# Causal attention on one core: masks over the diagonal tiles only, buffers cleared one by one on two engines, and the plasticity tables made a stage earlier

### Which function is being tuned?

```
qkv = x @ Wqkv_w + Wqkv_b                      # 16 heads of 8 dimensions
scores = einsum('bhid,bhjd->bhij', q, k) * scale
causal_mask = triu(full((L, L), -10000.0), 1)  # L = 256
attn = softmax(scores + causal_mask, axis=-1)
y_softmax = einsum('bhij,bhjd->bhid', attn, v)
retention = 1.0 - sigmoid(Lambda_raw)
state = retention * state + Gamma * hebbian    # one step per token
y_t = einsum('bhij,bhj->bhi', W_static + state, q_t)
alpha = sigmoid(gelu(x @ gate_w1 + gate_b1) @ gate_w2 + gate_b2)
y = alpha * y_softmax + (1.0 - alpha) * y_stp
return y @ out_w + out_b
```

### What was edited?

1. In form A a mask product is added only to the two diagonal tiles (quarters 0 and 3 of the 128x512 tile), 256 columns where there were 512; in form B only to the tile of queries that meets the diagonal, again 2 x 128 columns for 2 x 256. The tiles that are wholly masked get their -10000 from row 64 of K and Q (`FULL`): 125 in the second half of the keys, -80 in the first half of the queries. The other half tile needs nothing.
2. K and Q are cleared buffer by buffer, each with semaphores of its own. VectorE clears buffer 0 of K, GpSimd the rest, and GpSimd sets row 64 and rows 96 to 98 afterwards. V is not cleared. A load waits only for its own buffer, and TensorE for the rows of that buffer. SP stores the maxima of unit 0 ahead of the load of unit 2.
3. The tables of the mix are made in the value stage: by GpSimd beside its work, by ScalarE and VectorE at the end of their lists.

```diff
@@ value_stage
                 over_pairs(act, B, unit)
+                mw.squash_on_act(act)
+
+            @block.gpsimd
+            def _(pool):
+                mw.build_on_pool(pool)
...
                 over_pairs(dve, B, unit)
+                mw.spread_on_dve(dve)
@@ attention_stage, SP
-                sp.wait_ge(zeroed, 3)
...
-                    if not early(n, LOADS):
+                    if early(n, LOADS):
+                        sp.wait_ge(K_zeroed, v + 1)
+                        sp.wait_ge(Q_zeroed, v + 1)
+                    else:
...
-                for v in range(LOADS - 1):
-                    load_ahead(v, v, 0)
+                load_ahead(0, 0, 0)
+                load_ahead(1, 1, 0)
                 put_maxima(0, 0)
+                load_ahead(2, 2, 0)
@@ attention_stage, GpSimd
-                pool.memset(K[:, :, :, :], 1.0).then_inc(zeroed, 1)
-                pool.memset(Q[:, :, :, :], 0.0).then_inc(zeroed, 1)
-                pool.memset(V[:, :, :, :, :], 0.0).then_inc(zeroed, 1)
+                def clear_queries(v):
+                    pool.memset(Q[:, v, :, :], 0.0).then_inc(Q_zeroed, 1)
+
+                def clear_keys(v):
+                    pool.memset(K[0:MROW, v, :, :], 0.0).then_inc(K_zeroed, 1)
+
+                def set_rows(v):
+                    pool.wait_ge(K_zeroed, v + 1)
+                    pool.memset(K[FULL:FULL + 1, v, :, P:L], BIG_B).then_inc(rows_set, 1)
+                    pool.wait_ge(rows_set, 3 * v + 1)
+                    pool.memset(Q[FULL:FULL + 1, v, :, 0:P], BIG_A).then_inc(rows_set, 1)
+                    pool.wait_ge(rows_set, 3 * v + 2)
+                    pool.memset(K[MROW:KR, v, :, :], 1.0).then_inc(rows_set, 1)
+                    pool.wait_ge(rows_set, 3 * v + 3)
+
+                clear_queries(0)
+                pool.wait_ge(Q_zeroed, 1)
...
+                pool.wait_ge(ones_set, 2)
+                set_rows(0)
+                for v in range(1, LOADS):
+                    clear_queries(v)
+                    pool.wait_ge(Q_zeroed, v + 1)
+                    clear_keys(v)
+                    set_rows(v)
@@ attention_stage, TensorE
                     if i == 0:
+                        if early(n, LOADS):
+                            pe.wait_ge(rows_set, 3 * n + 3)
                         pe.wait_ge(K_loaded[v], loads * 16 * K_DMAS)
...
-                        pe.matmul(sa[:, i % 2, :], scaled[:, :], maskA[:, :, :].rearrange("p s t -> p (s t)"),
+                        quarters = sa[:, i % 2, :].rearrange("p (q t) -> p q t", t=P)
+                        pe.matmul(quarters[:, 0:4:3, :], scaled[:, :], above[:, :].unsqueeze(1).to_broadcast([P, 2, P]),
...
-                            pe.matmul(sb_[:, c0(u, c), 2 * x:2 * x + 2, :], scaled[:, :],
-                                      maskB[:, t, :].unsqueeze(1).to_broadcast([P, 2, L]),
+                            pe.matmul(sb_[:, c0(u, c), 2 * x:2 * x + 2, t * P:(t + 1) * P], scaled[:, :],
+                                      below[:, :].unsqueeze(1).to_broadcast([P, 2, P]),
...
-                pe.wait_ge(zeroed, 3)
-                if causal or clip:
-                    pe.wait_ge(masks_ready, 8 if causal else 3)
+                pe.wait_ge(masks_ready, 6)
@@ attention_stage, VectorE
+                dve.memset(K[0:MROW, 0, :, :], 0.0).then_inc(K_zeroed, 1)
@@ MixWeights: the tables wve, gw2e, bks, gb2n, leak, retain, keep, same, select, wstat move here from mix_stage
+    def squash_on_act(self, act):
+        act.wait_ge(self.fetched, 16 * self.COUNT)
+        act.activation(self.leak[:, :], self.lam[:, :], ACT.Sigmoid).then_inc(self.squashed, 1)
+
+    def spread_on_dve(self, dve):
...
+        dve.wait_ge(self.prepared, 4 + self.C // L + 2 * HD)
@@ mix_stage, ScalarE
-                act.activation(leak[:, :], lam[:, :], ACT.Sigmoid).then_inc(lam_squashed, 1)
-                act.wait_ge(prepared, 4)
```

More of the change, by code:

```diff
@@ L612, in attention_stage @@
     PAIRS = [(0, 0), (1, 0), (2, 0), (0, 1), (1, 1), (0, 2)]
+    FULL = 64
     MROW = 96
@@ L647, in attention_stage @@
         if causal:
-            maskA = st.sb("maskA", [P, 2, L], BF16)
-            maskB = st.sb("maskB", [P, 2, L], BF16)
+            above = st.sb("above", [P, P], BF16)
+            below = st.sb("below", [P, P], BF16)
             scaled = st.sb("scaled", [P, P], BF16)
@@ L1613 @@
     COUNT = 12 + 3 * HD
+    C = 512
     def __init__(self, nc, st, t):
@@ L1631, in __init__ @@
         self.bo = st.sb("bo", [P, P])
-        self.fetched = st.sem("fetched")
+        self.wve = st.sb("wve", [P, HD, P])
+        self.bks = st.sb("bks", [P, 1])
+        self.leak = st.sb("leak", [P, HD])
+        self.retain = st.sb("retain", [P, HD])
+        self.keep = st.sb("keep", [P, HD, self.C])
+        self.same = st.sb("same", [P, P])
+        self.select = st.sb("select", [P, HD, P])
+        self.wstat = st.sb("wstat", [P, P])
+        self.gw2e = st.sb("gw2e", [D // 2, P])
+        self.gb2n = st.sb("gb2n", [P, 1])
+        self.fetched = st.sem("fetched")
+        self.built = st.sem("built")
+        self.squashed = st.sem("squashed")
+        self.retained = st.sem("retained")
+        self.kept = st.sem("kept")
+        self.prepared = st.sem("prepared")
     def fetch(self, sp):
@@ L1649, in fetch, with build_on_pool @@
                     sp.dma_start(dst[:, i:i + 1], src[:, i, :].unsqueeze(2)).then_inc(self.fetched, 16)
+    def build_on_pool(self, pool):
+        same = self.same
+        pool.memset(same[:, :], 1.0).then_inc(self.built, 1)
+        pool.memset(self.select[:, :, :], 0.0).then_inc(self.built, 1)
+        pool.wait_ge(self.built, 2)
+        sv = same[:, :].rearrange("p (h c) -> p h c", h=H)
+        pool.affine_select(out=sv, in_=sv, compare_op=ALU.is_ge, fill=0.0, base=0,
+                           pattern=[[-HD, H], [0, HD]], channel_multiplier=1).then_inc(self.built, 1)
+        pool.wait_ge(self.built, 3)
+        pool.affine_select(out=sv, in_=sv, compare_op=ALU.is_ge, fill=0.0, base=HD - 1,
+                           pattern=[[HD, H], [0, HD]], channel_multiplier=-1).then_inc(self.built, 1)
@@ L1735, in _ @@
             def _(pool):
-                pool.memset(same[:, :], 1.0).then_inc(built, 1)
-                pool.memset(select[:, :, :], 0.0).then_inc(built, 1)
-                pool.wait_ge(built, 2)
-                sv = same[:, :].rearrange("p (h c) -> p h c", h=H)
-                pool.affine_select(out=sv, in_=sv, compare_op=ALU.is_ge, fill=0.0, base=0,
-                                   pattern=[[-HD, H], [0, HD]], channel_multiplier=1).then_inc(built, 1)
-                pool.wait_ge(built, 3)
-                pool.affine_select(out=sv, in_=sv, compare_op=ALU.is_ge, fill=0.0, base=HD - 1,
-                                   pattern=[[HD, H], [0, HD]], channel_multiplier=-1).then_inc(built, 1)
                 for g in range(STEPS):
```

96 lines of the change are left out of this document (38 added, 58 removed).

### What did one profiled run look like?

One profiled execution on the slowest core, in us unless ns is written; L12 is line 12 of the kernel. 1 busy time (PEld: TensorE's weight loads), 2 busy tenths in 40 slices (PEclk: granted clock), 3 DMA queues, 4 the chain that ended last, 5 costly groups with the idle time before them and its releaser, 6 DMA issues. The chain is left out here.

```text
span 6650.4 us, 131603 instructions
## 1 busy us (share of the span) xinstructions
PE 5404.1 (81%) x46329; PEld 2876.5 (43%) x46375; DVE 4733.9 (71%) x8638; ACT 3033.4 (46%) x4565; POOL 2130.6 (32%) x2655
## 2 busy tenths in 40 slices
PE   3588766888888759965879999996667899999769
PEld 2243343222222234433558888885535233333234
DVE  6466966999999664458557777754455999999654
ACT  0233234777777612232424444432214677777522
POOL 0101535777777610022155555532206000000000
PEclk6899977999999979988988888876778999999879
DMA  2221054222222210012443343332118222222200
GB/s 67 44 45 21 8 176 151 58 60 59 59 59 60 56 31 1 0 40 98 149 131 113 114 123 110 114 91 69 44 32 272 58 67 67 64 65 65 60 12 13
DMA packets 739188, 487.08 MB, mean 73 GB/s; under 512 B 510936, under 2 KB 672449, under 8 KB 733057
## 3 DMA queue, kind: packets, MB, share of 16 engines
q1 hardware_dynamic: 738688, 480.04, 25.5%
HBM read 282.34 MB, written 196.37 MB: 72 GB/s over the span
## 5 line engine op out<-in xcount | busy, mean ns | idle before, releaser
L1271 POOL TENSOR_SCALAR c0a_prob<-c0a_raised 128x1024 f32<-128x1024 f32 (+1 forms) x832 | 864.7, 1039 | 360.2 <-ACT c0a_raised L1507 328.5
L1507 ACT ACTIVATE c0a_raised<-c0a_sb 128x1024 f32<-128x1024 f32 (+1 forms) x832 | 836.3, 1025 | 313.3 <-PE c0a_sb L1318 310.1
L1507 ACT ACTIVATE c1a_prob<-c1a_sb 128x1024 f32<-128x1024 f32 (+1 forms) x832 | 828.4, 1029 | 200.9 <-PE c1a_sb L1318 197.1
L1395 DVE TENSOR_REDUCE c1a_pmax<-c1a_sa 128x2 f32<-128x802 f32 (+1 forms) x704 | 698.3, 992 | 64.3 <-PE c1a_sa L1286 61.7
L1395 DVE TENSOR_REDUCE c0a_pmax<-c0a_sa 128x2 f32<-128x802 f32 (+1 forms) x704 | 697.0, 990 | 52.4 <-PE c0a_sa L1286 49.5
L1286 PE MATMUL c0a_sa<-c0a_K,c0a_Q 48*128 48x401 bf16 (+1 forms) x2048 | 469.5, 348 | 183.3 <-DVE c0a_pmax L1395 107.1
L1286 PE MATMUL c1a_sa<-c1a_K,c1a_Q 48*128 48x401 bf16 (+1 forms) x2048 | 464.7, 345 | 104.3 <-DVE c1a_pmax L1395 46.1
L1337 PE MATMUL c0a_pv<-c0a_prob,c0a_V 128*9 128x256 f32 x6656 | 522.5, 385 | 4.7 <-POOL c0a_prob L1271 4.1
L1337 PE MATMUL c1a_pv<-c1a_prob,c1a_V 128*9 128x256 f32 x6656 | 517.9, 382 | 0.9 <-issue 0.5
L1286 PEld LDWEIGHTS c0a_sa<-c0a_K,c0a_Q 48*128 48x128 bf16 x2048 | 128.2, 93 | 668.4 <-DVE c0a_pmax L1395 357.7
L3110 PE MATMUL dd_lb<-dd_src 64*128 64x128 f32 (+1 forms) x3584 | 356.5, 345 | 40.3 <-DVE dd_AB L3301 16.5
(11 more groups left out here) (608 smaller groups left out, 11009.2 us busy)
## 6 DMA issues: line engine op xcount, KB each, us to landing
dd_src<-unit_in SPq DMA_DIRECT2D x32, 1024.0 KB, 8.0
k_ctx<-c0k_parts SPq DMA_DIRECT2D x16, 1200.8 KB, 6.1
c0a_K<-k_ctx SPq DMA_DIRECT2D x128, 150.1 KB
k_ctx<-c1k_parts SPq DMA_DIRECT2D x16, 1200.8 KB, 6.1
c1a_K<-k_ctx SPq DMA_DIRECT2D x128, 150.1 KB
unit_in<-ds_raw SPq DMA_DIRECT2D x32, 512.0 KB, 2.6
unit_v<-ds_vs SPq DMA_DIRECT2D x32, 512.0 KB, 2.6
unit_in<-dp_res SPq DMA_DIRECT2D x32, 512.0 KB, 2.9
```

What stands on the lines that cost most here:

```text
L1271: pool.tensor_scalar(prob[0:r, in_ring(v, c), :, :, :], raised[0:r, in_ring(v, c), :, :, :], 1.0, math.exp(-FLOOR), ALU.min, ALU.max).then ...
L1395: dve.tensor_reduce(pmax[:, u, :, 2 * pr + s, k], sa2[:, :, 0:w], AX.X, ALU.max).then_inc(a_reduced, 1)
L1507: act.activation(dst[0:r, in_ring(v, c), :, :, :], sb_[0:r, in_both(v, c), :, :, :], ACT.Exp).then_inc(b_exp, 1)
```

### What were the times without the change?

| | us |
|---|---|
| median of 3 runs | 6656.17 (6647.71 to 6657.78) |
| the profiled execution | 6652.13 |
| its span | 6650.4 |
| TensorE busy in the span | 5404.1 (81%) |
| VectorE busy | 4733.9 (71%) |
| ScalarE busy | 3033.4 (46%) |
| GpSimd busy | 2130.6 (32%) |

### Did it help?

Run time went down by 1.0%.

The changed kernel takes 6589.48 us in the median of four runs (6582.13 to 6591.34), the kernel before on the same chip 6655.76 (four runs, 6647.71 to 6657.78): ratio 0.9898, 95% interval 0.9884 to 0.9912. 6589 us were forecast. The profiled executions took 6591.34 and 6652.13 us, 60.8 apart.

What follows compares the result with a forecast made beforehand. Bounds: in s0 a TensorE loop with VectorE's reductions, chunks 4 and 5 by reduce, transpose, split and DMA, a serial start; VectorE in m0. 35 + 1.3 + 21.7 + 4.9 = 62.9 us off 6652.1 gave 6589; range 6572 to 6612.

Steps and rivals of the forecast that it cites:

- The masks, 35 us: Steady s0 units: half-width masks save 0.107 us each where TensorE sets the pace, 2.5 us a unit over 14 units.
- Worth nothing, by place: In s0, three a0 masks (covered by the reduction) and four masks of chunks 4 and 5 (covered by waiting) gain nothing.
- The wait for the maxima at 2 us: End of each s0 unit: TensorE's wait for the maxima's DMA grows by 0.43 us, to about 2 us.
- The last unit, 1.3 us: Last unit of s0: it has no form A, so its 12 narrower masks gain 1.3 us.
- The end of v0, 3.9 us lost: Tables added behind v0's work on VectorE start s0 at 170.8 instead of 166.87 us, 3.9 us lost (2.5 to 6).
- The start of s0: Clearing buffer by buffer lets load 0 go early: 21.7 us gained by unit 1's B scores, v0's loss paid (15 to 26).
- Cause and price of the casts: Start of s0: each cast of unit 0's split waits for one GpSimd memset, ending at 208.5 instead of 203.5 us.
- the queue behind load 3: Start of s0: unit 1's maxima queue behind load 3's data, so its B scores start at 236 instead of 232.6 us.
- m0, 4.9 us: Start of m0: VectorE scans 8.5 us earlier but loses 3.6 beside `hebb`, gaining 4.9 us (2 to 8.5).
- VectorE as the bound: Rival, s0 loop: it moves to VectorE or the DMA, half the gain per unit stays, 6606 us; chance 0.11.
- Half mask at full price: Rival, s0 masks: a half mask costs as much as a whole one, 6627 us; chance 0.04.
- Clock: Rival, s0: waits for the maxima drop TensorE's clock, 11 us a unit, 6754 us with 15 units; chance 0.03.

Runs made afterwards that it cites:

- wide_all: The changed kernel with every mask matmul back at its old width of 512 columns; 6625.42 us, ratio 0.9957.
- wide_b23: The changed kernel with only the masks of score chunks 2 and 3 (four matmuls a unit) back at 512 columns; 6588.47 us, one run.
- wide_b67: The changed kernel with only the masks of score chunks 6 and 7 (four matmuls a unit) back at 512 columns; 6587.52 us, one run.
- tables_back: The changed kernel with the plasticity tables made at the start of m0 again; 6587.76 us, ratio 0.9900.
- gated: The changed kernel with GpSimd waiting for the split of the first maxima before it clears buffers 2 and 3; 6592.69 us, one run.
- load3_late: The changed kernel with load 3 issued behind the second unit's maxima; 6590.49 us, one run.
- best: `start_early3` with the tables spread on VectorE behind the split of the first maxima instead of at the end of v0; 6573.54 us, ratio 0.9885.
- start_early3: The changed kernel with VectorE clearing all buffers but the first Q, GpSimd quiet during the first split, load 1 waiting for load 0; 6576.85 us, ratio 0.9890.
- best_again: `best` run once more, beside the unedited changed kernel on the same chip; 6576.52 us, ratio 0.9877.
- clear_back: The changed kernel with K, Q and V cleared whole on GpSimd ahead of all loads, third load ahead of the first maxima; 6608.04 us, ratio 0.9932.

### Why was the prediction right, point by point?

- **The masks, 35 us.** The steady unit fell from 23.58 to 21.06 us, 2.52 for 2.5 forecast, and `wide_all` gave it back. From B(1) to the last maxima it is 38.2 us: 1.2 in the rest of unit 1 and 37.0 in 13 intervals between maxima. Two intervals of the kernel before, 26.45 and 24.47 us, were 3.0 and 0.9 longer than their neighbours, and no such one is in this profile; without them 33.1 are left for 13 intervals. The term was right, and 3.9 us on top are chance: in `after_again`, the same code, the way from the maxima of unit 1 to the last ones took 302.5 us instead of 296.6.
- **Worth nothing, by place.** Shown for the masks of chunks 4 and 5 by the pair `wide_b23`, `wide_b67`, though not for the forecast's reason, that the wait for the maxima grows. For the three a0 no run was made.
- **The wait for the maxima at 2 us** was wrong: it is 0.67 to 0.69, as at the undisturbed handover before. I had taken the 1.57 of the earlier trace rows for the usual case; it was one of the two long ones. No time hung on it, as B starts 3.29 us behind the issue of the maxima at either width. Nor did the wait grow by 0.43: what the narrower masks leave in chunks 4 and 5 shows as 0.45 us ahead of the last values, in a wait for VectorE's copy.
- **The last unit, 1.3 us:** from the issue of m0's first load back to its maxima it took 22.52 us for 24.10, 1.6.
- **The end of v0, 3.9 us lost.** The last small product starts at 169.67, GpSimd's first memset at 171.05 for 166.87: 4.2, of which 0.9 was there before the tables began (the last bias stands at 163.79 for 162.90). Without the tables, in `tables_back`, load 0 is issued 3.7 us earlier.
- **The start of s0.** In brackets is the forecast. Issue 174.65 (174.4), data in 12.8 us rather than 15, so form A at 187.45 (189.4); B(0) at 210.69 (211), load 3 at 221.34 (220.5), B(1) at 235.53 (236). Two misses cancel: the data came 2.2 us sooner, and form A with the finding of the maxima took 14.4 us up to the first cast (187.45 to 201.88), where I had 13 "as before"; before, it was already 13.85. The split took 6.95 us (6.5), each cast waiting for one memset as forecast, and B followed it after 1.9 us (2.5). Cause and price of the casts are shown by `gated`, 4.6 to 5.2 us where I had 5; the queue behind load 3 by `load3_late`, 2.6 to 3.2 us where I had 3.4. (GpSimd's clearing of K and Q is nineteen instructions, not the sixteen counted above.)
- **m0, 4.9 us:** 4.8 to the first blend, 4.6 to the first load behind `m0`; 3.4 by `tables_back`.
- **Rivals.** VectorE as the bound: it has 36.81 of 50 us, and from unit 2 on no interval between maxima is above 21.1 us. Half mask at full price: 0.22 us for two. Clock: 1.00 from 260 to 480 us, with 0.7 us gaps, so the rival did not come true in this profile. Its mechanism is there all the same: at the start of the stage, from 185 to 200 us, the clock is 0.50, from 235 to 239, behind the wait of 3.77 us, it is 0.57, and in `after_again` it fell inside one unit behind a wait of 1.56 us (last section). By the earlier trace rows, where 1.57 us left it at full, I had taken such a wait as safe.
- **The sum,** 62.9 forecast, is 66.8 at the landmark behind `m0`: 24.3 to the maxima of unit 1, 36.3 over the 14 intervals to the last, 1.6 in the last unit and 4.6 in `m0`. What is more than forecast is the 3.9 us of the two long intervals; the stages behind took them back in the profiled pair (60.8). That the median of the runs, 6589.48, meets the 6589 to half a microsecond is luck: the forecast took 62.9 us from a profiled execution that was 3.6 us under the median before, the medians are 66.3 apart, and the same kernel gave 6594.14 in `after_again`. What the record bears out is the terms.

### What carries over to other kernels?

Price a narrower instruction by where it stands in the loop of waits: here the same 0.107 us was worth all or nothing, and the chunk's own rows told which. Setup that is split so that the first load goes early gave its whole length here (load 0 20.6 us earlier, B(1) 22.4), but look at once at what the setup then runs beside (casts behind memsets) and at the queue that loads, small results and stores share: moving one load behind one result only moved the wait to the stores. A table moved from the head of one stage to the tail of the stage before gained nothing here; look for a place where its engine waits anyway. `best` tried that: form A starts 2.3 us before that of `start_early3`, and `m0` keeps its gain (238.5 us to the first load behind it, for 242.9 in `tables_back`).

### What did the runs show of the hardware?

- A cast of 32x128 on VectorE takes 0.21 us with GpSimd quiet and 1.51 to 3.22 beside GpSimd's memsets, where it ends 0.07 us behind the memset that was running; subtractions with two inputs take 0.28 in both; the 16 reductions of form A from PSUM kept their 0.69 us beside the memsets.
- VectorE's memset of 96x4096 bf16 runs as 96x2048 uint32 in 1.76 us, GpSimd's of the same size takes 3.51; seven of VectorE's beside GpSimd's kept their 1.76. GpSimd's memset of a single row of 2048 takes 1.80 us, of 3x4096 as long as of 96x4096, 3.51: the time went by the elements of a row, not by the rows.
- The long handovers. In the first two turns of the loop over units most profiles have one to three units that take 0.7 to 3 us more, at different places; this kernel's first profile and `best_again` have none. (`wide_b23` has one of 1.7 us late in the loop.) In `after_again`:

```profile
362.26 2.77 SPq L786 DMA_DIRECT2D s_Q<-s_mparts  x3
...
366.42 0.39 PE L901 MATMUL s_sb<-s_below,s_scaled 128*128 128x256 bf16 x2 [1.56 <-DMA s_Q<-s_mparts]
...
385.75 1.90 SPq L786 DMA_DIRECT2D s_Q<-s_mparts  x3
```

  The issue of the maxima takes 2.77 us instead of 1.9, TensorE waits 1.56 instead of 0.68, and the unit takes 23.49 us instead of 21.06. Why the issue is slow there stays open; no run was made for it. But the wait is only 0.9 us of these 2.4. The rest goes with TensorE's clock, by a window of the same profile (columns as in the earlier trace rows):

```profile
366.00:369.00 3.00, 2.58 (x19) 1.27 (x20) 0.73 (x3) 1.02 (x1) 0.00 (x0) 0.70 0.07 11
```

  The long units of all profiles fall into two groups. In 11 of them the granted clock falls to between 0.50 and 0.52 in stretches of 2 us, and they take 2.2 to 2.9 us more; in the others it stays at 1.00, and they take 0.7 to 1.7 more. The waits for the maxima don't tell the groups apart: 1.33 to 1.99 us where the clock fell, but also 1.56 (twice, `clear_back`), 1.95 (`after_again`) and 2.01 (`tables_back`) where it didn't.
